# Q and K high parts written straight from the projection bank by ScalarE, low parts by VectorE from the same bank

### What is the reference?

```python
q, k, v = (split(x @ W.T + b) for W, b in ((Wq, bq), (Wk, bk), (Wv, bv)))
attn = softmax(where(causal, q @ k.T / sqrt(16), -inf))
x = layernorm(x + (attn @ v) @ Wp.T + bp)
x = layernorm(x + softmax(x @ ctx.T - 1e9 * ~causal) @ ctx)
x = layernorm(x + x @ (ternary(Wf) * scale).T)
```

### Which lines change?

For sequences 1 to 7, ScalarE adds the bias while it writes the fp32r high parts directly from the bank; VectorE then computes (bank + bias) - high from the bank, in two instructions of 128x256. The float32 tile `qk_full`, ScalarE's third instruction per half (`high_parts`) and GpSimd's subtract go. The next user of the bank waits for the low parts where it waited for ScalarE's copy, and ScalarE's copy waits for the stack DMAs that read the same buffer before. The order strings of all engines are new; the warm matmuls in them go from 25 to 29 (warmA), from 13 to 20 (warmB) and from 27 to 29 (warmC).

```diff
@@ gpsimd
-            def low_parts(i, c):
-                b = (2 * (i + 1) + c) % 2
-                pool.wait_ge(full_hi_ok, 2 * i + c + 1)
-                pool.tensor_tensor(out=qk_parts[:, b, :, 1, :], in0=qk_full[:, b], in1=qk_parts[:, b, :, 0, :].bitcast(F32),
-                                   op=ALU.subtract).then_inc(full_lo_ok, 1)
@@ scalar
-                if g - 3 > 0:
-                    act.wait_ge(full_lo_ok, g - 3)
-                q_to, k_to = (q_all[:, c, :], k_all[:, c, :]) if n == 0 else (qk_full[:, g % 2, 0, :], qk_full[:, g % 2, 1, :])
+                if n - 1 > 0:
+                    act.wait_ge(stack_in[c], STACK_DMAS * D * (n - 1))
+                high = qk_parts[:, g % 2, :, 0, :]
+                q_to, k_to = (q_all[:, c, :], k_all[:, c, :]) if n == 0 else (high[:, 0, :], high[:, 1, :])
...
-            def high_parts(i, c):
...
-                act.activation(qk_parts[:, g % 2, :, 0, :], qk_full[:, g % 2], ACT.Copy).then_inc(full_hi_ok, 1)
@@ vector
+            def low_parts(i, c):
+                n = i + 1
+                b = (2 * n + c) % 2
+                dve.wait_ge(kq_ok, 2 * n + c + 1)
+                if n - 1 > 0:
+                    dve.wait_ge(stack_in[c], STACK_DMAS * D * (n - 1))
+                for at in range(2):
+                    last = dve.scalar_tensor_tensor(out=qk_parts[:, b, at, 1, :], in0=ps_head[:, at * S:(at + 1) * S],
+                                                    scalar=vecs[:, at, c:c + 1], in1=qk_parts[:, b, at, 0, :].bitcast(F32),
+                                                    op0=ALU.add, op1=ALU.subtract)
+                last.then_inc(low_ok, 1)
@@ tensor, qk
-                if n < 2 and c == 1:
-                    pe.wait_ge(kq_ok, 2 * n + 1)
+                if n == 0 and c == 1:
+                    pe.wait_ge(kq_ok, 1)
+                elif n == 1 and c == 1:
+                    pe.wait_ge(low_ok, 1)
@@ tensor, v
-                pe.wait_ge(kq_ok, 2 * n + 2)
+                if n == 0:
+                    pe.wait_ge(kq_ok, 2)
+                else:
+                    pe.wait_ge(low_ok, 2 * n)
@@ tensor, mT
-                    pe.wait_ge(kq_ok, 2 * n + 3)
+                    pe.wait_ge(low_ok, 2 * n + 1)
```

More of the change, by code:

```diff
@@ L44 @@
 PARTS = {"qk": 2, "kq": 2, "qB": 2, "maxr": 8, "least": 2, "negmax": 2, "mT": 2, "nmT": 2, "exp": 8, "sel": 8, "av": 4, "y": 2,
-         "div": 2, "ynT": 2, "ynT_hi": 2, "ynT_lo": 2, "hi": 2, "lo": 2, "stk": 2}
+         "div": 2, "ynT": 2, "ynT_hi": 2, "ynT_lo": 2, "lo": 2, "stk": 2}
 BY_HALF = ("proj z0 stats0 aggr0 pow0 norm0 h1T h1T_copy score sc softmax rsum pT p2T xav z1 stats1 aggr1 pow1 norm1 "
@@ L51 @@
     "tensor":
[8 rows of a table removed]
-        "ffn ",
-    "scalar":
[L62 to L71, removed]
@@ L72 @@
-    "vector":
[L73 to L80, removed]
[4 rows of a table removed]
@@ L85 @@
-    "gpsimd":
[L86 to L93, removed]
[9 rows of a table added]
@@ new lines @@
+    "scalar":
+        "xT_hi w_hi kq w_hi*2 xT_hi kq w_hi v_copy xT_hi kq*2 v_copy xT_hi nmT exp*4 nmT exp kq exp*2 ynT_hi nmT "
+        "exp kq exp*2 v_copy xT_hi exp ynT_hi exp nmT exp kq exp*3 nmT exp norm0 exp kq h1T_copy exp ynT_hi*2 "
+        "v_copy exp xT_hi nmT softmax exp kq exp p2T norm0 exp h1T_copy ynT_hi nmT exp norm1 kq exp h2T_hi "
+        "softmax exp v_copy xT_hi exp ynT_hi p2T exp nmT exp kq exp norm1 exp h2T_hi exp nmT ynT_hi exp kq exp "
+        "norm0 exp v_copy xT_hi nmT h1T_copy exp kq exp*2 softmax exp p2T ynT_hi*2 nmT exp kq exp norm1 exp*2 "
+        "h2T_hi v_copy exp nmT norm0 exp ynT_hi exp kq exp h1T_copy exp nmT softmax exp p2T kq ynT_hi exp norm0 "
+        "exp v_copy exp nmT h1T_copy norm1 ynT_hi exp softmax exp h2T_hi p2T exp ynT_hi exp nmT exp norm1 exp*2 "
+        "h2T_hi exp nmT exp ynT_hi norm0 exp*2 h1T_copy exp norm0 softmax h1T_copy p2T ynT_hi*2 softmax p2T "
+        "norm1 norm0 h2T_hi h1T_copy norm1 softmax norm0 p2T h2T_hi h1T_copy softmax p2T norm1 h2T_hi norm1 "
+        "h2T_hi ",
@@ new lines @@
+    "vector":
+        "xT_lo w_lo*3 maxr abs_part maxr w_lo maxr lo maxr least bias_copy lo maxr tern_scale tern_sign*2 "
+        "tern_join maxr*3 least maxr*3 y lo maxr least ynT maxr*2 lo y maxr ynT maxr least maxr*3 lo z0 maxr "
+        "least y maxr stats0 aggr0 maxr ynT maxr y lo maxr least ynT maxr sc z0 rsum maxr stats0 aggr0 maxr lo y "
+        "maxr z1 least ynT stats1 aggr1 maxr sc maxr lo y maxr ynT rsum h2T_lo maxr least z2 stats2 maxr aggr2 "
[3 rows of a table added]
+        "maxr rsum stats0 aggr0 ynT maxr lo z1 y maxr least stats1 aggr1 maxr norm2 ynT maxr sc y maxr rsum ynT "
[4 rows of a table added]
@@ new lines @@
+    "gpsimd":
+        "qB xT_lo qB xT_lo negmax bias*3 xT_lo sel*3 negmax sel*3 div sel negmax ynT_lo sel*2 div sel xT_lo "
+        "negmax sel ynT_lo sel*4 negmax div sel pow0 sel bias sel div sel ynT_lo negmax ynT_lo sel xT_lo sel "
+        "pow0 bias sel div sel negmax ynT_lo pow1 sel*2 div sel xT_lo sel negmax ynT_lo sel pow2 sel pow1 sel*2 "
+        "negmax div sel ynT_lo sel pow0 bias sel*2 negmax pow2 xT_lo sel div sel*2 div sel negmax ynT_lo*2 sel "
+        "pow1 sel*2 pow0 sel negmax div sel bias sel ynT_lo sel pow2 sel negmax sel div sel pow0 ynT_lo sel bias "
+        "div sel negmax pow1 sel ynT_lo sel div sel*2 negmax ynT_lo sel pow1 sel*2 pow2 sel negmax div sel pow0 "
+        "ynT_lo sel pow2 div sel*2 pow0 sel div ynT_lo*2 pow1 pow0 pow1 pow0 pow2 pow1*2 pow2*3 ",
@@ L94 @@
     "sync":
         "load_xT load_w load_vecs load_w*2 load_xT copy_masks load_w*2 load_bp load_x load_ctx load_x load_ctx "
-        "load_x load_ctx load_xT*3 stk*2 load_xT stk*2 load_xT load_x stk*2 load_ctx load_xT stk load_x stk "
-        "store stk load_ctx load_x stk*2 load_ctx load_x store stk*2 load_x load_ctx store stk load_ctx store*6 ",
+        "load_x load_ctx load_xT*3 stk*2 load_xT stk*2 load_xT stk load_x stk load_xT load_x stk load_ctx stk "
+        "load_ctx stk load_x store stk store stk load_ctx stk load_x stk load_x load_ctx stk store load_ctx "
@@ L98 @@
+        "store*6 ",
 }
@@ L189, in decoder_layer @@
         q_odd = sb("q_odd", [P, EC, S])
-        qk_full = sb("qk_full", [P, 2, 2, S])
         qk_parts = sb("qk_parts", [P, 2, 2, 2, S], F32R)
@@ L263, in decoder_layer @@
         cst, vcst, idle_ok = sem("cst"), sem("vcst"), sem("idle_ok")
-        full_hi_ok, full_lo_ok, stack_in = sem("full_hi_ok"), sem("full_lo_ok"), [sem(f"stack_in{i}") for i in range(EC)]
+        low_ok, stack_in = sem("low_ok"), [sem(f"stack_in{i}") for i in range(EC)]
         masks_ok, half_ok, sign_ok = sem("masks_ok"), sem("half_ok"), sem("sign_ok")
@@ L338, in stack @@
                 n = i + 1
-                sp.wait_ge(full_lo_ok, 2 * i + c + 1)
+                sp.wait_ge(low_ok, 2 * i + c + 1)
                 if n - 2 > 0:
@@ L467, in power @@
                 return step
-            run("gpsimd", dict(xT_lo=lambda n, k: split_x(pool, n + 1), sel=sel, qB=odd_queries, lo=low_parts, negmax=negate, div=div,
+            run("gpsimd", dict(xT_lo=lambda n, k: split_x(pool, n + 1), sel=sel, qB=odd_queries, negmax=negate, div=div,
                                ynT_lo=ynT_low, bias=add_bias, pow0=power(0), pow1=power(1), pow2=power(2)))
@@ L580, in h2T_high @@
                     .then_inc(h2T_hi_ok, len(halves(n, k)))
-            run("scalar", dict(w_hi=w_high, xT_hi=x_high, kq=keys_queries, hi=high_parts, v_copy=v_copy, nmT=nmT,
+            run("scalar", dict(w_hi=w_high, xT_hi=x_high, kq=keys_queries, v_copy=v_copy, nmT=nmT,
                                exp=exp, ynT_hi=ynT_high, norm0=normalize(0), norm1=normalize(1),
@@ L769, in _ @@
                                tern_sign=tern_sign, tern_join=tern_join,
-                               bias_copy=bias_copy, maxr=max_read, least=least, y=y_read, ynT=ynT_of, z0=z0, z1=z1, z2=z2,
+                               bias_copy=bias_copy, maxr=max_read, lo=low_parts, least=least, y=y_read, ynT=ynT_of, z0=z0, z1=z1, z2=z2,
                                stats0=stats(0), stats1=stats(1), stats2=stats(2), aggr0=aggregate(0), aggr1=aggregate(1),
```

### What does the profiler show before the change?

How to read it: one execution, slowest core, us unless ns; L and a number is a source line. 1 busy time by engine, 2 the same in 40 slices (tenths; PEclk the granted TensorE clock), 3 DMA queues, 4 the chain that set the end, 5 groups by cost and what they waited for, 6 DMA issues and landing times.

```text
span 213.2 us, 6869 instructions; the slowest of 8 cores (212.3 to 213.2 us)
## 1 busy us (share of the span) xinstructions
PE 196.7 (92%) x2650; PEld 146.8 (69%) x2662; DVE 161.7 (76%) x387; ACT 128.4 (60%) x254; POOL 132.9 (62%) x226
## 2 busy tenths in 40 slices
PE   7998999999899999999999999999999899888970
PEld 2687655766677777878687878887767676576540
DVE  5276735655595688967987999779979989589894
ACT  4443433647377867687479657974885566736620
POOL 7344783466577867597588686945976456724421
PEclk9999999999999999999999999999999999999998
DMA  6991772062636454553633436626470100110004
GB/s 159 231 253 55 162 153 77 3 125 44 135 98 128 93 117 120 126 109 91 139 93 70 85 74 131 170 54 125 109 180 21 32 0 3 49 52 2 2 0 148
DMA packets 20962, 20.37 MB, mean 96 GB/s; under 512 B 2681, under 2 KB 19266, under 8 KB 20930
## 3 DMA queue, kind: packets, MB, share of 16 engines
q1 hardware_dynamic: 20930, 19.94, 39.3%
HBM read 6.77 MB, written 2.10 MB: 42 GB/s over the span
## 4 chain that ended last, share of the span: by engine, by line
PE 51%; DVE 21%; issue 8%; POOL 6%; ACT 5%; SPq 3%; DMA 3%; POOLq 0%; DVEq 0%; ACTq 0%
PE ps_head L780 13%; PE ps_max L915 12%; DVE rowmax L654 7%; PE ps_av L982 7%; PE ps_tail L780 4%; DMA xT_raw<-in_xT 3%; DVE bnst L718 3%; PE ps_tail L788 3%; PE ps_max L921 2%; POOL rstd L461 2%; PE ps_tail L1054 2%; DVE h L699 2%; ACT h L550 2%; DVE o_sb L743 2%; PE ps_st L925 1%
## 5 line engine op out<-in xcount | busy, mean ns | idle before, releaser
L654 DVE TENSOR_REDUCE rowmax<-ps_max 128x6 f32<-128x768 f32 x64 | 60.9, 952 | 26.7 <-PE ps_max L921 26.3
L532 ACT ACTIVATE probs<-ps_st 128x768 f32<-128x768 f32 x64 | 51.7, 807 | 31.4 <-PE ps_st L937 30.5
L399 POOL TENSOR_SCALAR_AFFINE_SELECT probs<-probs 128x512 f32<-128x512 f32 x64 | 40.6, 637 | 29.0 <-ACT probs L532 28.8
L915 PE MATMUL ps_max<-k_stack,q_stack 32*128 32x256 f32 x224 | 31.6, 299 | 2.3 <-DVE rowmax L654 0.9
L925 PE MATMUL ps_st<-q_stack,k_stack 32*128 32x256 f32 x224 | 31.5, 299 | 0.2
L915 PEld LDWEIGHTS ps_max<-k_stack,q_stack 32*128 32x128 f32 x224 | 21.2, 182 | 11.9 <-issue 5.3
L461 POOL TENSOR_TENSOR rstd<-vareps,neg_half 128x2 f32<-128x2 f32 (+1 forms) x27 | 18.0, 671 | 16.6 <-DVE negmean L733 10.2
L982 PE MATMUL ps_av<-probs,v_ext 128*32 128x128 f32 (+1 forms) x512 | 27.4, 332 | 0.5 <-DVE y_raw L675 0.3
L915 PE MATMUL ps_max<-k_cross,q_stack 32*128 32x256 f32 x224 | 25.6, 273 | 0.0
L925 PE MATMUL ps_st<-q_stack,k_cross 32*128 32x256 f32 x224 | 25.3, 273 | 0.0
L937 PE MATMUL ps_st<-negmax_t,pick 2*128 2x256 bf16 (+3 forms) x256 | 21.7, 246 | 0.0
(11 more groups left out here) (154 smaller groups left out, 522.7 us busy)
## 6 DMA issues: line engine op xcount, KB each, us to landing
q_stack<-qk_parts SPq DMA_DIRECT2D x28, 128.0 KB, 2.3
k_stack<-qk_parts SPq DMA_DIRECT2D x28, 128.0 KB, 2.4
k_cross<-qk_parts SPq DMA_DIRECT2D x56, 64.0 KB, 2.1
xT_raw<-in_xT SPq DMA_DIRECT2D x8, 256.0 KB, 3.5
xt<-in_x SPq DMA_DIRECT2D x8, 256.0 KB, 3.5
out<-o_sb SPq DMA_DIRECT2D x7, 256.0 KB, 2.5
w_raw<-in_weights SPq DMA_DIRECT2D x5, 256.0 KB, 4.3
ctx_sb<-in_ctx SPq DMA_DIRECT2D x8, 77.0 KB
```

Of the source, the lines that this page charges most:

```text
L399: pool.affine_select(out=part, in_=part, compare_op=ALU.is_ge, fill=0.0, base=0, pattern=[[0, 4], [1, P]], channel_multiplier=-1).then_inc ...
L532: act.activation(probs[:, g % 2, r].rearrange("p b h q -> p h b q"), ps_st[:, :].rearrange("p (h b q) -> p h b q", h=2, b=4)[:, :, 0:3], A ...
L654: dve.tensor_reduce(rowmax[:, g % 2, r // 2, 2 * (r % 2):2 * (r % 2) + 2, :], ps_max[:, :].rearrange("p (h w) -> p h w", h=2)[:, :, 0:3 * ...
L915: return pe.matmul(ps_max[:, 512 * h + at:512 * h + at + keys.stop - keys.start], q[:, queries], key[:, keys], start=start, stop=False, sk ...
```

### How long did it take before?

| what | us |
|---|---|
| median of 3 runs (lowest to highest) | 214.61 (214.29 to 215.49) |
| profiled execution: its own time | 214.98 |
| profiled execution: span of its slowest core | 213.2 |
| spans of its 8 cores | 212.3 to 213.2 |
| TensorE matmul (PE) busy | 196.7 (92%) |
| VectorE (DVE) busy | 161.7 (76%) |
| GpSimd (POOL) busy | 132.9 (62%) |
| ScalarE (ACT) busy | 128.4 (60%) |

### What was predicted before the run?

The prediction took TensorE to bound the kernel in the middle, with VectorE second. It summed 214.6 + 1.3 (VectorE load) + 0.7 (warm matmuls) - 0.5 (shorter split) - 0.7 (GpSimd relief) = 215.4 us, range 212.0 to 218.2.

### Faster or slower?

The changed kernel takes 222.92 us (median of four runs, 222.53 to 224.37) against 214.72 us: a ratio of 1.04, 95% interval 1.0339 to 1.0462. It is slower by 8.2 us. (One more execution, in which the cores of one die had mean clocks of 0.82 and 0.90 and that took 244.59 us, is not counted.)

The account below looks back on a forecast made before the run.

Parts of the forecast that it names:

- VectorE's price: VectorE: 28 added instructions of 0.474 us, 13.3 us in all; about 19.0 of 20 us busy mid-kernel, over 20 late.
- The relief: ScalarE loses 14 copies (8.8 us), GpSimd 14 subtracts (18.0 us); both engines already had slack.
- The share of VectorE's load that reaches the end: A tenth of VectorE's added 13.3 us reaches TensorE through late row maxima: 1.3 us slower.
- the sum, 214.6 + 1.3 + 0.7 - 0.5 - 0.7: Start 214.6, VectorE's load 1.3, warm matmuls 0.7, less 0.5 for shorter split, less 0.7 for GpSimd relief: 215.4 us.
- 0.7 us back: Less GpSimd work should bring masks and negated maxima sooner: 0.7 us gained.
- 0.7 us for the added warm matmuls: TensorE: 13 more warm matmuls, 3.1 us, mostly early where it has idle time; 0.7 us charged.
- 0.5 us back: The split gets about 1 us shorter; priced at 0.5 us gained in all, at the first stack only.
- The strongest way to the other side: VectorE's gaps absorb low parts; new order closes TensorE's early waits, shortens tail: near 212.5 us; chance of over 0.5% faster 0.34.

Follow-up runs that it names:

- low parts almost free: Changed kernel with five extra warm matmuls in the late waits and VectorE's low parts cut to 2 columns per half: 217.04 us, ratio 1.0092.

### Why the prediction missed the size

The forecast was 215.4 us, range 212.0 to 218.2, with slower as the likeliest direction. The direction held, but mostly for a reason that the forecast did not have; the time of 222.92 us lies outside.

The main cause of the measured outcome is TensorE's clock. On the slowest core of the profiled execution it is granted half speed (1.2 GHz) from 176 to about 186 us, and briefly again near 190 us. Over the four runs the median of the slowest span is 221.1 us and the median span of cores with a full clock 215.5 us: 5.6 of the 8.2 us (a little less, as the slowest of eight cores lies some tenths above their median without any fall). The rest is 2.8 us on a core with a full clock, 1.2 us up to the last exponential of attention and 1.6 us in the tail behind it. The clock's part was shown by experiment: with five matmuls that nobody reads put into TensorE's waits between 166 and 175 us, 1 of 32 cores had a low mean clock instead of 17 of 32, and the ratio fell from 1.04 to 1.0113 (1.0019 to 1.0206); with the same five put where TensorE does not wait, the late waits stayed, 27 of 56 cores fell, and the kernel took 225.06 us against 214.81 us. The late waits come with the new order of the steps: the old split run in the new order has them, and the new split run in the old order has not. The Trainium skill, "TensorE: Matmul & The Clock Gate", section "A second HAM failure mode: psum-queue depth-cycling", tells of a kernel in which brief idling of TensorE between groups of matmuls makes its clock swing between the two levels; the trace of core 0 agrees, with 1.00 ahead of waits of 0.32 and 0.49 us and 0.50 behind them, while core 1 kept 1.00 behind the same waits.

Point by point:

- VectorE's price was right. Two instructions of 0.474 us per half were forecast; the new row has a median of 0.475 us. About 19.0 busy microseconds of 20 were forecast for the stretch from 105 to 125 us; 19.30 were measured. The same reading was wrong for the late stretch, 145 to 165 us: over 20 were forecast and 18.64 measured (18.43 before), as the last low part ends near 153 us and only 1.0 us of this work lies in it. In all VectorE became 8.3 us busier, not 13.3: the new row counts 12.0 us, and its other work took less.
- The relief was right in size and worth little: GpSimd lost 17.7 us (18.0 forecast), ScalarE 7.1 us (8.8 forecast).
- The share of VectorE's load that reaches the end, forecast as a tenth of 13.3 us or 1.3 us, was right in size: with the low parts cut to 2 columns, cores with a full clock ended 0.8 us earlier, and 1.4 us earlier (1.0 us less the difference of the chips) where the late waits were filled as well. The tenth was a guess, and its path, late row maxima, is not borne out: TensorE waited for row maxima 0.4 to 0.9 us between 20 and 200 us before (cores 0, 1 and 4), 0.5 to 0.6 us on three of the four cores with a full clock after (1.3 us on the fourth), and 1.3 us on such a core with the low parts cut.
- The step that failed is the sum, 214.6 + 1.3 + 0.7 - 0.5 - 0.7: it had no term for the clock, although the forecast itself spoke of new order strings with 13 more warm matmuls. They were priced as work of 0.7 us. That the strings also decide where TensorE waits late, and that such waits can cost the clock, was not asked. The low parts are not needed for the loss: with only 2 columns of them left the same late waits stood there, to the tenth of a microsecond, and 10 of 32 cores fell.
- One term of the sum had the wrong sign: 0.7 us back because GpSimd, with less work, would bring masks and negated maxima sooner. TensorE's waits for these two between 20 and 200 us rose from 0.8 us (cores 0, 1 and 4 of before) to 1.9 to 3.1 us (the four cores with a full clock), although its 1.0 us of waits for another GpSimd step, the low part of the attention output, went. Two of the three late waits that the fillers filled, 0.29 and 0.49 us, are for negated maxima.
- The other two terms, 0.7 us for the added warm matmuls and 0.5 us back because the first operands are split sooner, were not measured by themselves.
- The strongest way to the other side, a new order with fewer early waits and a shorter tail, came only in its first half. TensorE's waits in the first 60 us shrank, from 2.5 to 3.9 us (cores 0, 1 and 4 of before) to 1.6 to 1.9 us on three of the four cores with a full clock (3.3 us on the fourth). Between 105 and 125 us TensorE lost it again (18.72 us busy instead of 19.91), and the tail grew by 1.6 us, of which 1.3 us go with the order: the tail is 30.3 to 30.5 us with the old split in the new order, and 29.3 to 29.5 us with the new split in the old one.

The change can't be judged without its order. The new split in the old order took 237.03 us (ratio 1.0955): the projection bank's next user waited 6.7 us for low parts, the longest wait 1.8 us. The old split in the new order took 228.38 us against 216.28 us. In both, the places of the moved steps were read from a trace and not tuned, so neither time is what that half of the change would cost at its best.

Open: why one core falls and another does not. Cores 0 and 1 had the same waits, and one fell. The busy time of the stretch does not separate them either (9.19 us of 10 and 9.20 us). The five matmuls both end waits and are wide, so which of the two keeps the clock was not told apart. The longer tail goes with the order but was not traced to a step; with the five matmuls in the waits and the low parts cut to 2 columns, a ratio of 1.0092 stays.

### What carries over to other kernels?

When a change comes with a new order of instructions, read the order as a change of its own, above all the waits of TensorE late in the kernel, where less work is left to cover them. Look at the spans and the granted clock core by core before any engine's busy time: with eight cores, the time is that of the one that falls, and a core at half clock shows as a busier TensorE. Here matmuls that nobody reads kept the clock when they stood in the waits; the same number elsewhere did not. Compare cores of the same kind, too: the last exponential is 0.2 us later between the slowest core of before and the fastest of after, and 1.2 us later between the medians.

### What did the runs show of the hardware?

Waits of half a microsecond at most were followed by ten microseconds at half clock (0.50 from 176 to 186 us on core 0), on four of eight cores, in the same place of the same program. The kernel before had waits there too, the longest also 0.5 us, and kept its clock there on all eight cores, at a busy time of 9.04 us of 10 on core 4. Core 4's waits of TensorE between 160 and 177 us, and the stretch:

```profile
PE ps_tail L788 <- ACT h L550: 0.5, 1, 0.5
PE ps_max L915 <- DVE rowmax L654: 0.4, 2, 0.2
```

```profile
170.00:180.00 10.00, 9.04 (x129) 6.72 (x120) 9.04 (x24) 6.35 (x12) 5.65 (x12) 1.00 0.01 2
```

So neither the busy time nor the length of the longest wait told ahead which kernel would fall. In sum its waits there are shorter, 0.7 to 0.9 us on its cores against 1.4 us in the changed kernel. In the profiled executions a fall began between 174 and 180 us on 4 of 8 cores of the changed kernel, on 5 of 8 with the low parts cut to 2 columns, and on 2 of 8 with the five extra matmuls put where TensorE does not wait, all with 1.4 us of waits in that place; on none of 8 cores each of the kernel before, of the changed kernel with the five matmuls in the waits (0.3 us of waits left on core 0) and of that one with the low parts almost free. Whether the sum of the waits decides was not tested by itself.
